# Attention masks: complementary masks made by halves of the targets, three source quads in the first half and two in the second

**Trace summary.** How to read it: one execution, slowest core, us unless ns; L and a number is a source line. 1 busy time by engine, 2 the same in 40 slices (tenths; PEclk the granted TensorE clock), 3 DMA queues, 4 the chain that set the end, 5 groups by cost and what they waited for, 6 DMA issues and landing times. The chain is left out here.

```text
span 2120.2 us, 39039 instructions
## 1 busy us (share of the span) xinstructions
PE 1941.6 (92%) x16021; PEld 1719.7 (81%) x16021; DVE 1269.6 (60%) x1872; ACT 1140.4 (54%) x1239; POOL 529.9 (25%) x336
## 2 busy tenths in 40 slices
PE   4969999999989499999959999579999999999998
PEld 4859999999987489999947877468888888888886
DVE  6789988888737767777677324542433434334342
ACT  4699988889855545555433233152534435244351
POOL 2044545554402312222202302370101102011021
PEclk9989999999999799999979999789999999999999
DMA  6466655564044578888687222183524435253432
GB/s 255 160 210 196 194 182 161 184 205 52 3 150 94 150 248 254 257 257 248 159 279 245 82 60 104 60 195 101 143 85 139 110 114 142 99 144 89 134 104 100
DMA packets 166812, 325.85 MB, mean 154 GB/s; under 512 B 16107, under 2 KB 53099, under 8 KB 162528
## 3 DMA queue, kind: packets, MB, share of 16 engines
q1 hardware_dynamic: 148352, 288.09, 42.3%
q0 software_dynamic: 18336, 35.98, 8.7%
HBM read 227.23 MB, written 105.50 MB: 157 GB/s over the span
## 5 line engine op out<-in xcount | busy, mean ns | idle before, releaser
L2199 DVE TENSOR_TENSOR moe_w_lo<-moe_raw,moe_w_hi 128x2048 fp32r<-128x2048 f32 x64 | 146.8, 2294 | 235.1 <-ACT moe_w_hi L2156 235.1
L835 PE MATMUL attn_acc<-heads_vals,gat_adj 128*128 128x99 bf16 x2048 | 282.9, 209 | 0.0
L833 PE MATMUL attn_acc<-heads_vals,one_x 128*128 128x99 bf16 (+1 forms) x2048 | 238.6, 230 | 14.0 <-DVE one_x L742 9.0
L833 PE MATMUL attn_acc<-heads_vals,heads_mask 128*128 128x99 bf16 (+1 forms) x2048 | 238.1, 230 | 0.0
L2156 ACT CAST moe_w_hi<-moe_raw 128x2048 fp32r<-128x2048 f32 x64 | 122.2, 1909 | 208.2 <-PE moe_y_ps L2124 192.6
L684 ACT ACTIVATE heads_mask<-gat_s_row,heads_big_s 128x2048 fp8e4<-128x2048 f32 x104 | 197.8, 1989 | 29.6 <-PE attn_acc L835 29.6
L833 PEld LDWEIGHTS attn_acc<-heads_vals,one_x 128*128 128x128 fp8e4 x2048 | 197.1, 98 | 15.0 <-issue 14.8
L835 PE MATMUL attn_acc<-heads_vals,attn_below 128*128 128x99 bf16 x2048 | 203.9, 212 | 3.0 <-issue 3.0
L684 ACT ACTIVATE one_x<-gat_s_row,heads_big_s 128x2048 fp8e4<-128x2048 f32 x101 | 192.1, 1988 | 23.4 <-PE attn_acc L835 23.4
L2284 POOL DMA_INDIRECT total<-moe_y,moe_token x28 | 63.8, 2280 | 551.8 <-DVE moe_y L2223 451.1
L177 PE MATMUL moe_h_ps<-moe_x_hi,moe_w_hi 128*128 128x512 f32 x512 | 199.6, 390 | 1.7 <-DVE moe_x_lo L2204 1.7
(11 more groups left out here) (393 smaller groups left out, 4851.4 us busy)
## 6 DMA issues: line engine op xcount, KB each, us to landing
moe_raw<-in_L_ffn_W_dram SPq DMA_DIRECT2D x64, 1024.0 KB, 5.1
sent<-all_zeros SPq DMA_DIRECT2D x12, 3084.0 KB, 15.8
gat_s_row<-s_rows SPq DMA_DIRECT2D x16, 1024.0 KB, 6.4
diff_a<-in_adj_dram SPq DMA_DIRECT2D x32, 512.0 KB, 5.5
one_seq<-sent SPq DMA_DIRECT2D x23, 514.0 KB, 4.0
gat_s_row<-in_adj_dram SPq DMA_DIRECT2D x10, 1024.0 KB, 5.0
ahead_wg<-in_L_ffn_w_gate_dram SPq DMA_DIRECT2D x12, 768.0 KB, 7.3
ahead_wu<-in_L_ffn_w_up_dram SPq DMA_DIRECT2D x12, 768.0 KB, 9.1
```

The costliest lines, as they stand in the source:

```text
L833: mm = pe.matmul(o[:, 0:first], mask[u][:, j, cols], both[:, 0:first], start=(j == 0 and b % 2 == 0), stop=(j == NT - 1), skip_group_check ...
L835: mm = pe.matmul(o[:, 3 * C1:6 * C1], second, both[:, 3 * C1:6 * C1], start=False, stop=(j == NT - 1), skip_group_check=True)
L2199: dve.tensor_tensor(w_lo[n % 2][:], raw[:, n % R], w_hi[n % 2][:], ALU.subtract).then_inc(w_low, 1)
```

**Timings so far.**

| | before |
|---|---|
| median of 3 runs | 2121.07 us (2119.99 to 2122.86) |
| profiled execution, its own time | 2121.91 us |
| its span | 2120.2 us |
| TensorE busy in the span | 1941.6 us (92%) |
| VectorE busy | 1269.6 us (60%) |
| ScalarE busy | 1140.4 us (54%) |
| from 200 to 600 us: TensorE / VectorE / ScalarE busy | 396.97 / 338.69 / 345.94 us |
| same stretch: granted clock of TensorE | 1.00 |

**Task.**

```python
seq = (x @ W_seq).reshape(N, H, DH)
score1 = jnp.einsum('nhd,d->hn', seq, a1)
score2 = jnp.einsum('nhd,d->hn', seq, a2)
scores = leaky_relu(score1[:, :, None] + score2[:, None, :], negative_slope=0.2)
scores = scores + (1.0 - adj)[None, :, :] * MASK_VAL
attn = jax.nn.softmax(scores, axis=-1)
hidden = jnp.einsum('hij,jhd->ihd', attn, seq).reshape(N, D_IN)
```

**Change tried.** The complement buffers become one for each half of the targets, `below[0]` with three quads and `below[1]` with two, in place of three whole-quad buffers in rotation. A flip makes 1024 targets of a quad. The first half of every head uses complements in quads 1, 2 and 3, the second half in quads 1 and 3 as before. The flips of the second half are issued at the start of the head itself, those of the first half of the next head after all of its masks, before the second half's combine.

```diff
@@ -604,7 +604,8 @@
     HW = N // 2
     NQ = NT // 4
     COMPARED = [(2, 5, 7, 10, 13, 15)] + [(7, 11, 15)] * (H - 1)
-    SPLIT = (1, 3)
+    SPLIT = ((1, 2, 3), (1, 3))
+    FLIPS = sum(len(quads) for quads in SPLIT)
 
     def compares(h, last):
         return sum(len(at) for at in COMPARED[:h]) + sum(j <= last for j in COMPARED[h])
@@ -615,9 +616,8 @@
     def masks_made(h, j):
         return j + 1 if h == 0 else NT + NQ * (h - 1) + j // 4 + 1
 
-    def flip_used(f):
-        h, last = f // len(SPLIT), 4 * SPLIT[f % len(SPLIT)] + 3
-        return (mask_used, h * (NT - 1) + last + 1) if last < NT - 1 else (half_done, START + 2 * (h + 1))
+    def flips(h, half, q):
+        return FLIPS * h + half * len(SPLIT[0]) + SPLIT[half].index(q) + 1
 
     def until_used(eng, h, j):
         if h >= 2 and j < NT - 1:
@@ -629,7 +629,7 @@
 
     with ExitStack() as st:
         c = Ctx(nc, st, "attn")
-        below = c.sb("below", [P, 3, 4, N], FP8)
+        below = [c.sb(f"below{half}", [P, len(quads), 4, HW], FP8) for half, quads in enumerate(SPLIT)]
         high = upper(vals)
         sums = c.sb("sums", [P, HB, 2 * C1])
         num, inv = c.sb("num", [P, HB, C1]), c.sb("inv", [P, 2, HB, 1])
@@ -742,13 +742,13 @@
                 dve.tensor_tensor(words(mask[h % 2], j, n), words(mask[h % 2], j, n), words(adj8, j, n),
                                   ALU.bitwise_and).then_inc(masked, 1)
 
-            def flip(h, q):
-                f = len(SPLIT) * h + SPLIT.index(q)
-                if f >= 3:
-                    dve.wait_ge(*flip_used(f - 3))
+            def flip(h, half, q):
+                if h:
+                    dve.wait_ge(half_done, START + 2 * (h - 1) + half + 1)
                 dve.wait_ge(masked, masks_made(h, 4 * q + 3))
-                dve.tensor_tensor(words(below[:, f % 3], 0, 4), words(adj8, 4 * q, 4), words(mask[h % 2], 4 * q, 4),
-                                  ALU.bitwise_xor).then_inc(flipped, 1)
+                cols = slice(half * HW, (half + 1) * HW)
+                dve.tensor_tensor(below[half][:, SPLIT[half].index(q)].bitcast(I32), adj8[:, 4 * q:4 * q + 4, cols].bitcast(I32),
+                                  mask[h % 2][:, 4 * q:4 * q + 4, cols].bitcast(I32), ALU.bitwise_xor).then_inc(flipped, 1)
 
             def first_masks():
                 dve.wait_ge(done.cast, NT)
@@ -763,8 +763,8 @@
                             compare(0, j)
                     for j in range(4 * q, 4 * q + 4):
                         apply(0, j, 1)
-                    if q in SPLIT:
-                        flip(0, q)
+                    if q in SPLIT[0]:
+                        flip(0, 0, q)
 
             def masks(h, q):
                 if q == 0:
@@ -773,8 +773,6 @@
                     if j // 4 == q:
                         compare(h, j)
                 apply(h, 4 * q, 4)
-                if q in SPLIT:
-                    flip(h, q)
 
             def combine(h, half):
                 n = 2 * h + half
@@ -797,9 +795,15 @@
             first_masks()
             for h in range(H):
                 for half in range(2):
+                    if half == 0:
+                        for q in SPLIT[1]:
+                            flip(h, 1, q)
                     if h + 1 < H:
                         masks(h + 1, 2 * half)
                         masks(h + 1, 2 * half + 1)
+                    if half == 1 and h + 1 < H:
+                        for q in SPLIT[0]:
+                            flip(h + 1, 0, q)
                     combine(h, half)
 
         def tensor(pe):
@@ -818,16 +822,15 @@
                         q = j // 4
                         if half == 0 and (j % 4 == 0 or h == 0):
                             pe.wait_ge(masked, masks_made(h, j))
-                        f = len(SPLIT) * h + SPLIT.index(q) if q in SPLIT else None
-                        if half == 0 and j % 4 == 0 and f is not None:
-                            pe.wait_ge(flipped, f + 1)
+                        if j % 4 == 0 and q in SPLIT[half]:
+                            pe.wait_ge(flipped, flips(h, half, q))
                         both = high[:, u, j].rearrange("p w s c -> p (w s c)")
                         for b in range(HB):
                             cols = slice(half * HW + b * P, half * HW + (b + 1) * P)
                             o = acc[half][:, b, 0:6 * C1]
 
-                            if f is not None:
-                                first, second = 3 * C1, below[:, f % 3, j % 4, cols]
+                            if q in SPLIT[half]:
+                                first, second = 3 * C1, below[half][:, SPLIT[half].index(q), j % 4, b * P:(b + 1) * P]
                             else:
                                 first, second = 6 * C1, adj8[:, j, cols]
                             mm = pe.matmul(o[:, 0:first], mask[u][:, j, cols], both[:, 0:first],
```

**Effect.** Faster: a run takes 0.55% less time than it did.

| | before | changed |
|---|---|---|
| median | 2121.07 us (2119.59 to 2122.86, 5 runs) | 2109.41 us (2108.59 to 2113.02, 5 runs) |
| ratio | | 0.9945, 95% interval 0.9933 to 0.9957 |
| profiled execution, its own time / span | 2121.91 / 2120.2 us | 2108.59 / 2106.8 us |
| attention, first to last matmul in that span | 483.06 us | 469.98 us |
| VectorE busy in the whole span | 1269.6 us | 1306.5 us |

The kernel is faster by 11.7 us, where 20 were forecast. In the profiled executions the gain is 13.3 us, and 13.1 of it lie in the attention.

What follows compares the result with a forecast made beforehand. The prediction took TensorE to set the pace in mid-attention, with VectorE's added flips fitting its idle time. 2121.1 - 20.6 (one turned quad a head) + 0.6 (taken off the gain) = 2101.1 us, range 2097.5 to 2108.

Steps and rivals of the forecast that it cites:

- TensorE's saving: Mid-attention, one quad pass a head falls from 4.31 to 3.02 us: 1.29 us a head, 20.6 us over 16 heads.
- VectorE's cost: Attention heads: five half flips replace two whole ones, 0.4 to 2.2 us more a head, about 0.7 expected; 2.16 idle left.
- The first heads: Attention start: head 0, paced by masks, gains about 1 us; head 1's first flip may be late by 0.5 us.
- A milder form, flips at 1.5 us: Milder case of contended VectorE half flips costing 3 us each; gives back a few microseconds at most; no separate chance given.

**Why the prediction was right in direction and wrong in size.**

The forecast was 2101.1 us in a range from 2097.5 to 2108; the kernel took 2109.41 us, 11.7 us less than before where 20 were forecast. Main cause of the gain: one more quad pass of a head without the wide matmul, 3.02 us in place of 4.31. With the new buffers and the new order but without that quad the kernel took 2124.35 us, ratio 1.0002 to the kernel before, so all of the gain is that quad.

Main cause of the missing part: VectorE had no time to spare. It works without a wait from the first combine until the end of head 13 and needs 28.28 us a head, where TensorE needs 28.07. By the traces, heads 0 to 12 fell 3.9 us short of the forecast, 3.5 of them in head 1, where TensorE stood for a complement that VectorE had not yet made. Another 2.9 us are head 13, from a gap in which TensorE waits for no engine, and 1.6 us are a difference between the timed and the profiled executions.

- TensorE's saving, forecast 1.29 us a head by the difference of two quads: right. Heads without waits went from 29.40 to 28.07 us, 1.33 us.
- VectorE's cost, the step that failed: "So 2.16 us are left for a cost of 0.4 to 2.2; I expect about 0.7". It measured 28.28 - 25.95 = 2.33 us a head, so nothing was left. The sum priced the flips alone. They went from 5.30 to 6.23 us, which is 0.9 and near the forecast. But the half flips of the second half were put at the start of a head, and pushed the masking ANDs and a comparison beside GpSimd's preparation of the next values: the four ANDs went from 10.23 to 12.00 us and the three comparisons from 4.16 to 4.63. (These parts add up to more than 2.33 us, for neighbouring records overlap by some tenths, and two short waits before flips are gone.) With GpSimd's preparation cut to a sixteenth, the ANDs took 9.5 us and VectorE idled 2.96 us a head again. The Trainium skill states in "SBUF — State Buffer", section "Who interferes with whom", that a VectorE instruction with two SBUF inputs contends with a GpSimd instruction that reads SBUF; the trace agrees, 3.93 us beside it and 2.29 us without.
- The trace of before held a warning. The forecast took VectorE's need from a head in which it waits for TensorE twice, 25.95 us. In heads 1 and 2 of the same trace it waits for nothing and needs 27.10 us for the same instructions, since its combine then meets GpSimd's work (GpSimd computes from 188.86 to 190.86 us). With 0.93 us more of flipping that makes 28.03, and the new head is 28.07 us long. The same instruction of the combine, in head 1 with that work beside it and in head 8 without:

```profile
189.08 2.07 DVE L791 TENSOR_TENSOR one_seq<-attn_sums,attn_num 128x264 f32<-128x264 f32 x1
389.47 0.43 DVE L791 TENSOR_TENSOR one_seq<-attn_sums,attn_num 128x264 f32<-128x264 f32 x1
```

- The first heads: a gain of 1 us in head 0 and a loss of 0.5 us in head 1 were forecast. Head 0 gained 0.87 us. Head 1 lost a wait of 2.44 us for its first complement and another 1.5 us in a quad at the lower clock, and was 2.73 us longer than before in place of 1.33 us shorter. The forecast named the place and undersized it: VectorE enters the stage with a backlog, which it had worked off by head 4 before the change, at 27.1 us of work in a head of 29.4, and now never works off. With the flips moved next to their masks head 1 took 28.09 us, but then heads 3 to 13 waited and took 28.7 us or more, and the attention took 470.01 us against 469.98 (with a gap in head 13 that was 1.65 us shorter, which nothing ties to the order of the flips).
- In the steady heads VectorE's pace cost little, 0.8 us over heads 2 to 12 in all, because the wait in head 1 had given VectorE a lead that TensorE used up only by head 9. With the tag fill cut into eight (next point) head 1 waited 0.95 us, and heads 2 to 15 took 28.24 to 28.32 us. With about 2 us of VectorE's flipping a head left out besides, heads 4 to 15 ran at TensorE's 28.07 us.
- Head 13 was not in the sum. In the trace of before it already takes 34.10 us, for a gap of 3.03 us in which TensorE waits for no engine, and a slow quad; after it the gap is 4.97 us and the head 35.68 us. With the transfer that fills the tag table, 4096 packets of 8 bytes in 32 KB, cut into eight, the gap is gone in both kernels, and they were 16.2 us apart in the time. That the gap goes is shown in the traces only: the kernel before gained nothing measurable by that cut (ratio 0.9999, 0.9985 to 1.0013). The gap's length differs between executions, 1.97 to 4.97 us in four of them, so the 2.9 us may be chance.
- "A milder form, flips at 1.5 us, gives back a few microseconds at most": the half flips took 1.25 us each, not 1.5, and yet VectorE's lack of time gave back the 3.9 us above. The size was about right; what caused it was the ANDs and the place of head 1's first flip, and not the price of a flip.
- The number forecast was reached by kernels that the forecast did not mean. With the tag fill in eight pieces, and in addition part of the flipping or of GpSimd's preparation left out, the kernel took 2101.9 and 2102.7 us, ratios 0.9902 and 0.9910. Most of that, by the traces, is the gap of head 13, which was not in the sum: the attention fell from 469.98 to 463.04 us by the eight pieces alone and to 462.16 and 461.65 us with VectorE relieved. Head 1 still waited 2.42 us in both. Against the kernel before with the same eight pieces the attention gained 16.3 and 16.8 us, not 20.
- The median is 1.6 us less of a gain than the profiled executions show (11.7 against 13.3). No run locates that; the stages behind and ahead of the attention spread over 4.8 us between traces.

**What to carry to other kernels.**

When work moves onto an engine that has 10% idle time, price the whole of that engine's new schedule, not the added instructions: ask beside which instructions of a neighbour each of them will now run, and compare the total with the new, shorter period. Take the engine's need from a stretch in which it doesn't wait, if the trace has one; its time less its idle time in a stretch where it does wait was 1.15 us a head too low here. An engine that enters a stage with a backlog needs spare time to work it off, and until it has, its waits turn up at the first deadline; moving the instructions about only moves the wait. Look also in the trace of before for a stretch that already takes longer than its neighbours, here head 13, for a cost that varies there can hide part of a gain or be taken for one.

**What the runs showed of the hardware.**

- A gap of TensorE costs more than its length: after 2.44 us of waiting the granted clock fell from 1.00 to 0.63 on average over the next 4.6 us, and a quad of 3.02 us took 4.52. The gap of head 13 did the same (5.0 us of waiting, then a mean clock of 0.54 over 5.7 us).
- A transfer of 32 KB in 8-byte rows took 14.4 us, and TensorE stood for the last 4.97 us of it, waiting for no engine; in the kernel before TensorE went on 1.9 us before the transfer landed. By the traces the likeliest reason is that the fetch of its instructions shares the DMA engines: a packet of the instruction queue took 2.4 and 5.0 us beside the transfer, and under 1.5 us elsewhere from head 1 on. The Trainium skill says in "Runtime: NRT & Kernel Launch", section "Instruction fetch mechanics", that each sequencer fetches its next block of instructions over a DMA queue of its own, and that the cost of crossing into a block is mostly hidden. The trace agrees in heads 2 to 12, 14 and 15, which hold no such gap; in the head with this transfer 4.97 us were not hidden.
- The same bitwise instruction of VectorE over 128x2048 words took 2.29 us alone and 2.6 to 3.9 us beside GpSimd. A semaphore wait for the instruction just before cost 0.18 us: 0.10 us after its end, against 0.08 us before it without such a wait.
